# Weights cast by the transfer itself, through GpSimd's DMA queue into a ring of 16 slots

### Which function is being tuned?

```python
def fake_quant(x, scale, zp):                       # to integers 0..255 and back
    q = clip(round(x / scale + zp), 0.0, 255.0)
    return (q - zp) * scale

def reference(x, ctx, g_xattn, g_ffn, ...):         # x (2, 512, 1024), ctx (2, 1024, 1024)
    x = x + tanh(g_xattn) * matmul(fake_quant(layernorm(x)), fake_quant(ctx))
    n = layernorm(x)
    gate = n @ (gate_t.astype(float32) * gate_s[:, None]).T     # gate_t, up_t (3584, 1024) int32 in -1..1
    up   = n @ (up_t.astype(float32) * up_s[:, None]).T
    hid  = silu(gate) * up
    return x + tanh(g_ffn) * (hid @ (down_t.astype(float32) * down_s[:, None]).T)   # down_t (1024, 3584)
```

### What does the change do?

GpSimd issues the weight loads; its DMA queue converts int32 to fp16 on the way, so that a piece lands in the ring ready for TensorE. The stage buffer, the casts on ScalarE and VectorE and their semaphores are gone. The context and its quantised form have buffers of their own. TensorE waits for the transfer of a piece, and a slot is loaded again when TensorE has used it. The first 16 pieces are asked for at the start, the others after GpSimd's two small steps for the scales. The work on hidden groups follows the sums without a lag in pieces; the two scale_block steps of VectorE stand after its last group.

```diff
-STAGE = 9
 RING = 16
-LAG = 2
...
-        stage = sb("stage", [P, STAGE, 2 * H], I32)
         w16 = sb("w16", [P, RING, 2 * H], F16)
-        ctx_stage = stage[:, 0:CTX_SLOTS, :]...
-        q_ctx = w16[:, RING - CTX_SLOTS:, :]...
+        ctx_stage = sb("ctx_stage", [P, KT, H], F32)
+        ctx_slots = ctx_stage[:, :, :].rearrange("p (s a) n -> p s (a n)", a=2)
+        q_ctx = sb("q_ctx", [P, KT, H], F16)
...
         @block.sync
-            for p in range(PIECES):
-                slot, before = (p + CTX_SLOTS) % STAGE, p - STAGE
-                ...
-                sp.dma_start(stage[:, slot, 0:piece_words(p)], piece_source(p)).then_inc(piece_in[p], 16)
...
         @block.gpsimd
+            def load(p):
+                if p >= RING:
+                    pool.wait_ge(piece_used, p - RING + 1)
+                pool.dma_start(w16[:, p % RING, 0:piece_words(p)], piece_source(p)).then_inc(piece_in[p], 16)
...
+            for p in range(RING):
+                load(p)
             pool.wait_ge(down_row_in, 16)
             nc.gpsimd.partition_broadcast(down_scale[:, :], down_row[:, :], P).then_inc(scale_spread, 1)
             pool.wait_ge(maxes_ready, 2)
             nc.gpsimd.partition_all_reduce(max_out[:, :], max_in, P, RMAX).then_inc(scale_max, 1)
+            for p in range(RING, PIECES):
+                load(p)
...
         @block.tensor
-                    pe.wait_ge(cast, f + 1)
+                    pe.wait_ge(piece_in[f], 16)
...
-                pe.wait_ge(dve_cast, p + 1)
+                pe.wait_ge(piece_in[p], 16)
...
         @block.scalar
-            for p in range(2, PIECES):
-                cast(p)
-                g = group_after(p, 0)
...
+            for g in range(GROUPS):
+                act.wait_ge(gate_summed, g + 1)
...
         @block.vector
-            for p in range(2, PIECES):
-                cast(p)
-                ...
+            for g in range(GROUPS):
+                sum_parts(g)
+                hidden(g)
+                hidden_low(g)
+            for b in range(len(DOWN_BLOCKS) - 1):
+                scale_block(b)
             finish_turned()
```

More of the change, by code:

```diff
@@ L96, in flamingo_block @@
         turned_a = ps16[:, A_BANK, :].rearrange("p (k m) -> p k m", k=KT)
-        stage = sb("stage", [P, STAGE, 2 * H], I32)
         w16 = sb("w16", [P, RING, 2 * H], F16)
-        ctx_stage = stage[:, 0:CTX_SLOTS, :].rearrange("p s n -> p (s n)").bitcast(F32).rearrange(
-            "p (k n) -> p k n", k=KT)
-        q_ctx = w16[:, RING - CTX_SLOTS:, :].rearrange("p s n -> p (s n)").rearrange("p (k n) -> p k n", k=KT)
+        ctx_stage = sb("ctx_stage", [P, KT, H], F32)
+        ctx_slots = ctx_stage[:, :, :].rearrange("p (s a) n -> p s (a n)", a=2)
+        q_ctx = sb("q_ctx", [P, KT, H], F16)
         x_row = sb("x_row", [P, X_ROW], F32)
@@ L179, in flamingo_block @@
         xT_lo = sem("xT_lo")
-        act_cast = sem("act_cast")
-        dve_cast = sem("dve_cast")
         piece_used = sem("piece_used")
@@ L192, in flamingo_block @@
         last_out_ready = sem("last_out_ready")
-        def group_after(p, steps):
-            g, rest = divmod(p - (GROUP - 1) - LAG - steps, GROUP)
-            return g if rest == 0 and 0 <= g < GROUPS else None
         block = stack.enter_context(nc.Block())
@@ L204, in _ @@
             for s in range(CTX_SLOTS):
-                sp.dma_start(stage[:, s, :].bitcast(F32), ctx_in[:, s, :]).then_inc(ctx_arrived[s], 16)
+                sp.dma_start(ctx_slots[:, s, :], ctx_in[:, s, :]).then_inc(ctx_arrived[s], 16)
             sp.dma_start(down_row[:, :], down_s).then_inc(down_row_in, 16)
-            for p in range(PIECES):
-                slot, before = (p + CTX_SLOTS) % STAGE, p - STAGE
[L210 to L216, removed]
-                sp.dma_start(stage[:, slot, 0:piece_words(p)], piece_source(p)).then_inc(piece_in[p], 16)
             for b, (first, width, _) in enumerate(DOWN_BLOCKS[:-1]):
@@ L283, in _ @@
                 weights = w16[:, f % RING, :].rearrange("p (a k m) -> p a k m", a=2, k=KT)
-                for a, cast, freed in ((0, act_cast, gate_summed), (1, dve_cast, up_summed)):
+                for a, freed in ((0, gate_summed), (1, up_summed)):
                     if j == 0 and g >= PSUM_SLOTS:
                         pe.wait_ge(freed, g - PSUM_SLOTS + 1)
-                    pe.wait_ge(cast, f + 1)
+                    pe.wait_ge(piece_in[f], 16)
                     for k in range(KT):
@@ L303, in _ @@
                 weights = w16[:, p % RING, 0:piece_words(p)].rearrange("p (f n) -> p f n", n=width)
-                pe.wait_ge(dve_cast, p + 1)
+                pe.wait_ge(piece_in[p], 16)
                 for t in range(tiles):
                     f = jj * nf + first + t
-                    if t == tiles // 2:
-                        pe.wait_ge(act_cast, p + 1)
                     if b == 0 and f % GROUP == 0:
@@ L328, in ctx_affine_tile @@
                 affine(ctx_stage[:, k, :], ctx_stage[:, k, :], R2, Z2).then_inc(ctx_affine, 1)
[L330 to L342, removed]
             act.wait_ge(x_in, 16)
@@ L369, in _ @@
             nc.scalar.activation(x1[:, :], x1[:, :], ACT.Identity, bias=rows[:, 1:2]).then_inc(x_ready, 1)
-            cast(0)
-            cast(1)
             nc.scalar.activation(rows[:, 0:1], rows[:, 1:2], ACT.Silu)
@@ L384, in _ @@
             nc.scalar.copy(x1T[:, :], ps[:, A_BANK, 0:P]).then_inc(x1T_ready, 1)
-            for p in range(2, PIECES):
-                cast(p)
-                g = group_after(p, 0)
[L389 to L401, removed]
+            for g in range(GROUPS):
+                act.wait_ge(gate_summed, g + 1)
+                if g:
+                    act.wait_ge(h_ready, g)
+                for j in range(GROUP):
+                    f = g * GROUP + j
+                    ins = nc.scalar.activation(silu[:, j, :], gate[:, j, :], ACT.Silu, scale=gs_eff[:, f:f + 1])
+                ins.then_inc(silu_ready, 1)
+                act.wait_ge(h_ready, g + 1)
+                nc.scalar.copy(hid[:, g * GROUP:(g + 1) * GROUP, 0, :], hfull[:, :, :]).then_inc(hid_hi, 1)
         @block.vector
@@ L457, in ctx_to_integers @@
                 to_integers(ctx_stage[:, k, :], q_ctx[:, k, :], clipped, q_ready)
[L459 to L471, removed]
             def sum_parts(g):
```

### Where does the old version spend its time?

How to read it: one execution, slowest core, us unless ns; L and a number is a source line. 1 busy time by engine, 2 the same in 40 slices (tenths; PEclk the granted TensorE clock), 3 DMA queues, 4 the chain that set the end, 5 groups by cost and what they waited for, 6 DMA issues and landing times.

```text
span 155.2 us, 2013 instructions; the slowest of 8 cores (152.8 to 155.2 us)
## 1 busy us (share of the span) xinstructions
PE 93.8 (60%) x673; PEld 61.9 (40%) x673; DVE 89.3 (58%) x207; ACT 79.8 (51%) x117; POOL 5.0 (3%) x12
## 2 busy tenths in 40 slices
PE   0000599117999996565576457644757466757863
PEld 0000334005888885453464346433422122323342
DVE  0287899888999955537456375364644411432342
ACT  3039998228188855436455465355534432433441
POOL 2000030000000000000000000000000000020020
PEclk9999999855899999999999999999999999999999
DMA  3999999999999999999999999999999999999991
GB/s 111 244 296 331 311 344 346 344 329 348 334 344 338 329 340 331 346 329 346 338 340 342 319 336 348 336 315 321 342 346 338 348 341 326 344 322 318 312 332 35
DMA packets 8651, 49.44 MB, mean 318 GB/s; under 512 B 961, under 2 KB 1601, under 8 KB 3650
## 3 DMA queue, kind: packets, MB, share of 16 engines
q1 hardware_dynamic: 8642, 49.32, 94.8%
HBM read 48.80 MB, written 0.52 MB: 318 GB/s over the span
## 4 chain that ended last, share of the span: by engine, by line
DMA 72%; PE 12%; ACT 8%; DVE 4%; issue 2%; SPq 0%; DVEq 0%; ACTq 0%
DMA stage<-in_down 36%; DMA stage<-in_gate_up 30%; PE ps L261 6%; DMA stage<-in_ctx 6%; ACT w L341 3%; PE ps L290 3%; ACT stage L324 2%; PE ps L271 1%; PE ps L315 1%; DVE x_row L572 1%; DVE stats L424 1%; ACT a_q L356 1%; ACT xq L351 1%; ACT aT L361 1%; PE ps L250 1%
## 5 line engine op out<-in xcount | busy, mean ns | idle before, releaser
L341 ACT CAST w<-stage 128x1024 f16<-128x1024 int32 (+5 forms) x52 | 45.5, 880 | 47.3 <-DMA stage<-in_down 24.0
L290 PE MATMUL ps<-xT,w 128*128 128x256 f16 x448 | 53.1, 277 | 20.8 <-ACT w L341 20.0
L470 DVE CAST w<-stage 128x1024 f16<-128x1024 int32 (+5 forms) x52 | 30.7, 591 | 52.1 <-DMA stage<-in_down 27.0
L290 PEld LDWEIGHTS ps<-xT,w 128*128 128x128 f16 x448 | 43.1, 99 | 30.9 <-ACT w L341 13.8
L315 PE MATMUL ps<-w,hid 128*128 128x512 f16 (+1 forms) x112 | 23.8, 354 | 12.8 <-DVE w L470 11.6
L315 PEld LDWEIGHTS ps<-w,hid 128*128 128x128 f16 x112 | 9.7, 98 | 26.9 <-DVE w L470 18.1
L396 ACT ACTIVATE silu<-gate,gs_eff 128x128 f32<-128x128 f32 x28 | 9.7, 393 | 6.4 <-DVE gate L483 6.3
L324 ACT ACTIVATE stage<-stage,x_row,der 128x1024 f32<-128x1024 f32 x8 | 9.5, 1230 | 3.2 <-DMA stage<-in_ctx 3.2
L250 PE MATMUL ps<-ident,a_q 128*128 128x128 f16 x8 | 1.0, 308 | 16.1 <-ACT a_q L356 16.1
L261 PE MATMUL ps<-w,aT 128*128 128x512 f16 x32 | 9.4, 468 | 1.2 <-ACT aT L361 1.2
L483 DVE TENSOR_REDUCE up<-ps 128x256 f32<-128x512 f32 x14 | 9.6, 684 | 0.6 <-PE ps L290 0.4
(11 more groups left out here) (69 smaller groups left out, 41.9 us busy)
## 6 DMA issues: line engine op xcount, KB each, us to landing
stage<-in_gate_up SPq DMA_DIRECT2D x28, 1024.0 KB, 23.6
stage<-in_down SPq DMA_DIRECT2D x7, 1024.0 KB, 27.6
stage<-in_ctx SPq DMA_DIRECT2D x4, 1024.0 KB, 13.2
stage<-in_down SPq DMA_DIRECT2D x5, 768.0 KB, 24.7
stage<-in_down SPq DMA_DIRECT2D x4, 384.0 KB, 18.3
stage<-in_down SPq DMA_DIRECT2D x5, 256.0 KB, 8.0
x_row<-in_x SPq DMA_DIRECT2D x1, 543.5 KB, 6.0
stage<-in_down SPq DMA_DIRECT2D x2, 192.0 KB, 10.2
```

What stands on the lines that cost most here:

```text
L290: mm = pe.matmul(ps[:, bank + a, j * 2 * P:(j + 1) * 2 * P], weights[:, a, k, :], xT[:, k, :, :].rearrange("p m c -> p (m c)"), start=(k = ...
L341: nc.scalar.copy(w16[:, p % RING, mine], stage[:, (p + CTX_SLOTS) % STAGE, mine]).then_inc(act_cast, 1)
L470: V.tensor_copy(w16[:, p % RING, mine], stage[:, (p + CTX_SLOTS) % STAGE, mine]).then_inc(dve_cast, 1)
```

### How fast was the old version?

| what | value |
|---|---|
| time, median of 3 (lowest to highest) | 157.32 us (157.15 to 157.8) |
| the profiled execution: its time / its span on the slowest core | 157.33 us / 155.2 us |
| busy over the span: TensorE, VectorE, ScalarE, GpSimd | 93.8, 89.3, 79.8, 5.0 us |
| queue of all loads and stores: packets, MB, share of 16 engines | 8642, 49.32, 94.8% |
| chain that ended last: DMA, PE, ACT, DVE | 72%, 12%, 8%, 4% |
| granted TensorE clock, mean on the eight cores | 0.956 to 0.967 |

### Faster or slower?

New time over old: 1.0040, so close to no change.

| kernel | median us | lowest to highest | runs |
|---|---|---|---|
| before | 157.38 | 156.95 to 158.31 | 17 |
| changed | 158.14 | 157.29 to 158.83 | 17 |

The ratio of changed to before is 1.0040, 95% interval 1.0023 to 1.0056: slower by 0.4%, some 0.6 us (the medians are 0.76 us apart). ScalarE's busy time in the profiled executions fell from 79.8 to 35.4 us and VectorE's from 89.3 to 63.9 us, and nothing of that reached the end.

A forecast was written before the change was run, and what follows sets the result against it. Transfers were taken to bound the kernel almost end to end: 157.3 us, less 0.3 for the last cast and about 0.5 for a fuller start, plus 2.6 for conversion and issue, gave 159.1; predicted 159 us, range 153.5 to 178.

The forecast's parts named there:

- the band of 0.5%: Whole kernel: time within 0.5% of the kernel before, chance 0.2.
- The sign: Whole kernel: slower, chance 0.53, against 0.27 for faster.
- The bound: Almost end to end: transfers bound the kernel; HBM still sends about 44 MB of int32, at 338 GB/s 130 us.
- The last cast: End of the path: only the last cast, 0.31 us begun at 151.00, lies on it; 0.3 us less.
- The fuller start: Start of the kernel: about 0.5 us less for a fuller start.
- The step that failed: Weight transfers: casting transfers and GpSimd's issue cost 2% of rate, 2.6 us; at 10% the time is 170 us.
- The front: Start: context some 10 us later, gate and up near 43 us instead of 37.5; TensorE catches up, the end unaffected.
- The other side: Memory reading sets the rate, conversion rides free, half the bytes written eases it by 1%: 155.2 us; faster had 0.27.

The follow-up runs named there:

- the best variant: The changed kernel with both additions on VectorE and SyncE's two block stores held until TensorE had used most pieces; 157.45 us, ratio 0.9974.
- the variants with the late start: The changed kernel with both additions moved from GpSimd to VectorE, without and with SyncE's block stores held; 158.42 us (1.0060) and 157.45 us (0.9974).
- the kernel with 1 MB loads: The kernel before with its weight loads issued by GpSimd instead of SyncE, still as int32 into the stage; 168.14 us, ratio 1.0678.

### Why was the prediction wrong?

- **The outcome.** 159 us was forecast, 1.6 us or 1% slower, and 0.4% slower was measured, 0.6 us. That lies within the band of 0.5%, which had been given a chance of 0.2. The sign came out as forecast by luck: the term that made it slower measured nothing, and other costs stood in its place.
- **The bound, and the main cause.** That reading the weights sets the pace, and nothing on ScalarE or VectorE, was right: the kernel reads 48.80 MB either way, at 335.8 GB/s before and 335.3 after (means of eight cores at 60 to 130 us). This is the main cause of the outcome: 76 us of casts on waiting engines were taken away and could give back only the last one. The Trainium skill ("DMA: Bandwidth & Descriptors", the section "Where 436 GB/s comes from") says that for transfers between HBM and SBUF the HBM side binds, at about 358 GB/s per core. By that rule halved writes bring nothing; the trace agrees in this, at a pace of about 336, below that figure.
- **The last cast.** Taking 0.3 us off for it fits the chain: a last cast of 0.31 us stood in it before, and after the change the last matmuls start 0.05 us after their weights have landed. At the end no gain is seen. Freed of the two new costs below, the changed kernel took 157.45 us beside 157.42 for the kernel before (ratio 0.9974, interval up to 1.0000), with its last step at 151.89 us against 151.85.
- **The fuller start.** 0.5 us was taken off for it, and no run shows it. In the first 20 us the DMA engines were busy for 0.89 of the time before and 0.90 after.
- **The step that failed.** The prediction charged 2%, 2.6 us, for converting on the way and for GpSimd's issue, as a lower rate. That cost is 0 within what the profiles show: the rates above differ by 0.5 GB/s, 0.2 us over the whole reading by estimate. A second check is the kernel before with its loads moved to GpSimd's queue and not converted: it read at 341 GB/s between its gaps. The number was a guess at a term without a row, and it stood where two other terms should have been.
- **First missing term: GpSimd behind its own loads.** The prediction treated the issue as a matter of rate. It is a matter of order: after its last load GpSimd starts no computing for 9.7 to 13.7 us (up to 15.5 us in a variant), and after a late last addition its drain, the wait that closes the program on an engine, takes 5.4 us instead of 1.1. On core 6 it ended the core at 155.8 us, SyncE having finished at 154.7. This is what made the changed kernel slower: over 17 executions its latest even core ended at 156.2 us on the mean instead of 155.3, and its latest odd core at 155.2 us as before, and in the trace GpSimd ends even cores only. With the two block stores held back but the additions left on GpSimd the kernel took 157.87 us (1.0017), and an even core was the slowest in all 12 executions.
- **Second missing term: the order of stores and weights.** With loads and stores in one queue the output of the finished blocks went behind all weights. With the loads on another queue it goes among them, and each 256 KB at some 336 GB/s puts the end off by 0.78 us, by estimate. The old kernel with only its first store on a queue of its own took 158.50 us (1.0052). The changed kernel with its additions on VectorE took 158.42 us (1.0060) with the store at 131 to 134 us, and 157.45 (0.9974) with both stores held to 147 us and later. The Trainium skill ("DMA: Bandwidth & Descriptors", "Queues, rings and completion order") says that a DMA engine takes turns between the queues that have work for it. A store on a second queue then doesn't wait for the loads ahead of it; the trace agrees, as the old kernel's store on its own queue landed 7.0 us after its issue on one core, before the last weights. In the changed kernel as it is this cost falls on the odd cores (155.2 us, and 154.4 with the stores held), which are not the slowest.
- **One term hid the other.** The stall also delayed the stores. Moving the additions to VectorE alone took the drain's cost off and put the store's on, and the time did not fall (1.0060 against 1.0040). That edit also moved GpSimd's first loads from 2.06 us to between 13.7 and 16.2 us, for a reason that is not shown, so what the additions alone are worth is not cleanly measured.
- **The front.** The prediction said that the late context (gate and up at 43 us forecast, 45.8 measured on the mean) is not felt at the end. That holds. With the context's transfers waited for first, those matmuls began 9.5 us earlier; on the four cores whose DMA engines stayed busy the last step did not move (152.14 us against 152.11). On the other four the engines were 18 to 30% idle for 5 us, and the kernel took 160.26 us (1.0175).
- **The other side.** The strongest way to a faster kernel was given as 155.2 us by easing the writes; the writes did not ease the reading, and the best variant took as long as the kernel before.

### What carries over to other kernels?

- In this kernel, which one transfer stream bounds, 76 us of busy time taken off other engines was worth nothing; first ask what the change does to the order of the bytes. Hold transfers that nobody waits for, such as stores of finished blocks, behind the loads that set the end, by a wait if a shared queue no longer does it.
- An engine that issues a deep queue of loads in software should not have to compute behind them, nor hold the last work of the kernel: look at its idle time put down to "issue" and at the closing drain of each engine.
- Two costs can hide each other. Removing one and seeing no gain does not clear it; remove both, then each by itself.
- Compare a variant's whole timeline with that of its parent before reading its time as the price of one edit: here moving two additions at the end shifted the first loads by some 12 to 14 us.
- Look at every core of every execution. A cost that ends only some of the cores shows there when the medians cannot tell.

### What did the runs show of the hardware?

- A transfer that casts int32 to fp16 read HBM at the pace of a plain one, 335.3 GB/s against 335.8.
- GpSimd's computing instructions started 9.7 to 13.7 us after its last load instruction in the changed kernel, 9.2 to 11.9 us after the first 16 casting loads in the variants with the late start, and 9.14 and 7.3 us after one in the kernel with 1 MB loads, though a load instruction is shown as taking only 0.53 us. What it waits for inside is not shown by any row.
- GpSimd's drain at the end took 1.1 us without loads of its own. With them it took 5.4 us after late additions (5.5 us without the conversion). After earlier additions (5.7 to 7.0 us), and with nothing behind the last load (19.6 to 21.1 us), it ended 1.5 to 1.7 us after VectorE's last step, before SyncE was done, and so cost nothing.
- With no addition left on GpSimd, one of its first small instructions started at 13.0 to 15.1 us instead of 1.42, in both kernels of that kind and on all cores. The cause is not shown.
